# A mixture-of-experts block on one core: weight and gate multiplied in ahead of the scatter, wider slot rows, the last expert passed on by blocks, two queues at the end

### What does this kernel compute?

```python
def _moe(x, Wr, W1, b1, W2, b2):
    ...
    probs_full = jax.nn.softmax(xt @ Wr, axis=-1)
    topv, topi = jax.lax.top_k(probs_full, TOPK)
    topv = topv / jnp.sum(topv, axis=-1, keepdims=True)
    onehot = jax.nn.one_hot(topi, E, dtype=x.dtype)
    rank = jnp.cumsum(onehot, axis=0)
    keep = (rank <= capacity).astype(x.dtype) * onehot
    w = jnp.einsum('tk,tke->te', topv, keep)
    h = jax.nn.gelu(jnp.einsum('td,edf->etf', xt, W1) + b1[:, None, :], approximate=False)
    y = jnp.einsum('etf,efd->etd', h, W2) + b2[:, None, :]
    out = jnp.einsum('te,etd->td', w, y)
    return out.reshape(Bsz, Sl, D)
...
x = x + ga * _L0_attn_ref(h, L0_attn_W_Q, L0_attn_W_K, L0_attn_W_V, L0_attn_W_O)
h = _layernorm(x, axis=-1) * (1 + cb) + sb
x = x + gb * _L0_ffn_ref(h, ...)
return x
```

### What does the change do?

A slot row becomes 260 values wide: row, number, two normalised weights and a spare place, and the batch's 128 gate values. The weights are worked out ahead of the scatter of each batch (for the last batch, of each tile of 128 tokens), and ScalarE copies the gate into the rows. In the expert stage ScalarE multiplies gate by weight for every slot (`gate_rows`: six operations for each expert, behind its GELUs), and VectorE multiplies the biased output by that. The next load into a slot buffer waits for `gate_rows`. The last expert is passed on in five single blocks, each with a PSUM bank of its own, instead of a group of three and one of two. At the end VectorE alone adds the two choices to the residual; SyncE's queue gathers the first choice and stores batches 0 and 2, and ScalarE's queue gathers the second choice and stores batches 1 and 3.

```diff
@@ -24,7 +24,9 @@
 SLOTS = TOPK * CAP
 SB = SLOTS // P
 FC = FF // P
-ROW = D + 4
+
+GATE = D + 4
+ROW = GATE + D
 NOWHERE = 1.0e6
 BIG = -1.0e30
 SCALE = float(DK) ** -0.5
@@ -52,6 +54,12 @@
 OUT_TILES = (range(SB // 2 + 1), range(SB // 2 + 1, SB))
+def out_parts(e):
+
+    parts = OUT_TILES if e < E - 1 else [range(n, n + 1) for n in range(SB)]
+    return [(len(OUT_TILES) * e + i, tiles) for i, tiles in enumerate(parts)]
+
+
 UNIT_BLOCKS = [[(0, 4, 0)], [(1, 4, 0)], [(0, 3, 0), (0, 1, 3 * P)], [(1, 3, 0), (1, 1, 3 * P)], [(0, 2, 0), (1, 2, 2 * P)]]
 UNITS = len(UNIT_BLOCKS)
 BLOCK_AT = {(j, n): (u, col) for u, blocks in enumerate(UNIT_BLOCKS) for j, n, col in blocks}
@@ -68,8 +76,8 @@
 FILL_AT = ((3, 14), (4, 2), (4, 10), (4, 18), (7, 14), (8, 2), (8, 10), (8, 18))
 FILL_PARTS = len(FILL_AT)
-TAIL_CHAIN = {"otr": 0, "ontr": 2, "oproj": 4, "ln2": 6, "norm2": 9, "h2tr": 12, "logit": 14, "rank": 16.9, "send": 17,
-              "gap": 19}
+TAIL_CHAIN = {"otr": 0, "ontr": 2, "oproj": 4, "ln2": 6, "norm2": 9, "h2tr": 12, "logit": 14, "gap": 15.5, "rank": 16.9,
+              "weight": 16.95, "send": 17}
 TAIL_LAG = 3
...
@@ -141,7 +149,7 @@
     tail = [(at + TAIL_LAG * q, (stage, B - 1, q) + ((q + 1,) if stage != "otr" else ()))
             for stage, at in TAIL_CHAIN.items() for q in range(NT)]
-    return items + [it for _, it in sorted(tail)] + [("weight", B - 1)]
+    return items + [("gate", B - 1)] + [it for _, it in sorted(tail)]
 SCHEDULE = schedule()
@@ -199,7 +207,15 @@
         ps_misc = ps[:, HALVES * PAIRS:, :]
         ps_xt = ps[:, 0:2, :].rearrange("p a s -> p (a s)")[:, 0:SLOTS]
         ps_hid = [ps[:, 2 + 2 * i:4 + 2 * i, 0:HALF] for i in range(2)]
-        ps_y = [ps_misc[:, i, 0:len(t) * D].rearrange("p (n d) -> p n d", d=D) for i, t in enumerate(OUT_TILES)]
+        ps_y = ps_misc.rearrange("p i (n d) -> p i n d", d=D)
+
+        def out_ps(e, lo, hi):
+
+
+            if e == E - 1:
+                return ps[:, (HALVES * PAIRS + lo) % (HALVES * PAIRS + MISCB), 0:D].unsqueeze(1)
+            i = lo in OUT_TILES[1]
+            return ps_y[:, i, lo - OUT_TILES[i][0]:hi - OUT_TILES[i][0], :]
         def misc(key):
             return ps_misc[:, MISC_BANK[key], :]
...
@@ -383,6 +400,20 @@
         STORES = 16 * len(PRODUCTS[0])
         STACK_LD = 16 * 2 * HALVES
+
+        def bring_back(queue, k):
+
+            for i in range(2):
+                queue.wait_ge(returned[i], 16 * SB * E // 2)
+            for b in range(B):
+                queue.dma_start(back[b][:, k], back_dram[k * T + b * S:k * T + (b + 1) * S, :]
+                                .rearrange("(n p) d -> p n d", p=P)).then_inc(back_ld[b][k], 16)
+
+        def send_out(queue, first):
+            for b in range(first, B, 2):
+                queue.wait_ge(sum_1, b + 1)
+                queue.dma_start(out[b].rearrange("(n p) d -> p n d", p=P), x_sb[:, b * NT:(b + 1) * NT, :]
+                                ).then_inc(out_st, 16)
         block = ctx.enter_context(nc.Block())
@@ -471,25 +502,15 @@
                 if e + 2 < E:
                     sp.wait_ge(xt_full, e + 1)
                     sp.wait_ge(dst_done, e + 1)
+                    sp.wait_ge(gated_done, e + 1)
                     load_slots(e + 2)
                     sp.wait_ge(w1_done, e + 1)
                     load_w1(e + 2)
                 if e >= 1 and e + 1 < E:
                     sp.wait_ge(y_full, 2 * e)
                     load_w2(e + 1)
-            for i in range(2):
-                sp.wait_ge(returned[i], 16 * SB * E // 2)
-            for b in range(B):
-                for k in range(TOPK):
-                    sp.dma_start(back[b][:, k], back_dram[k * T + b * S:k * T + (b + 1) * S, :]
-                                 .rearrange("(n p) d -> p n d", p=P)).then_inc(back_ld[b][k], 16)
-            for b in range(B):
-                if b % 2:
-                    sp.wait_ge(mix_d, b // 2 + 1)
-                else:
-                    sp.wait_ge(mix_p, b // 2 + 1)
-                sp.dma_start(out[b].rearrange("(n p) d -> p n d", p=P), x_sb[:, b * NT:(b + 1) * NT, :]
-                             ).then_inc(out_st, 16)
+            bring_back(sp, 0)
+            send_out(sp, 0)
             sp.wait_ge(out_st, 16 * B)
...
@@ -617,6 +638,8 @@
                     b, lo, hi = it[1:]
                     pool.wait_ge(slot_done, NT * b + hi)
                     pool.wait_ge(h2_done, NT * b + hi)
+                    pool.wait_ge(weight_done, NT * b + hi)
+                    pool.wait_ge(gate_done, b + 1)
                     pool.wait_ge(zeroed, FILLS)
                     for i in range(lo, hi):
                         for k in range(TOPK):
@@ -625,20 +648,13 @@
                                 h2[b % 2][:, i, :], None, bounds_check=E * SLOTS - 1, oob_is_err=False,
                             ).then_inc(sent[b % 2], 16)
             for e in range(E):
-
-                for n in range(SB):
-                    pool.wait_ge(y_done, 2 * e + (n in OUT_TILES[1]) + 1)
-                    pool.indirect_dma_start(
-                        back_dram[:, :], bass.IndirectOffsetOnAxis(ap=dst[:, e, n:n + 1], axis=0),
-                        y_sb[e % 2][:, n, :], None, bounds_check=TOPK * T - 1, oob_is_err=False,
-                    ).then_inc(returned[e % 2], 16)
-            for b in range(0, B, 2):
-
-                pool.wait_ge(mix_1, b + 1)
-                link(pool.tensor_tensor(mix[:, b], mix[:, b], bc[:, b, 3, :].unsqueeze(1).broadcast_to([P, NT, D]),
-                                        ALU.mult))
-                pool.tensor_tensor(x_sb[:, b * NT:(b + 1) * NT, :], x_sb[:, b * NT:(b + 1) * NT, :], mix[:, b], ALU.add
-                                   ).then_inc(mix_p, 1)
+                for part, tiles in out_parts(e):
+                    pool.wait_ge(y_done, part + 1)
+                    for n in tiles:
+                        pool.indirect_dma_start(
+                            back_dram[:, :], bass.IndirectOffsetOnAxis(ap=dst[:, e, n:n + 1], axis=0),
+                            y_sb[e % 2][:, n, :], None, bounds_check=TOPK * T - 1, oob_is_err=False,
+                        ).then_inc(returned[e % 2], 16)
         @block.tensor
@@ -853,15 +869,16 @@
             def output(e):
                 pe.wait_ge(w2_ld[e % 2], 16 * (e // 2 + 1))
-                for i, tiles in enumerate(OUT_TILES):
-                    if e:
-                        pe.wait_ge(y_done, 2 * (e - 1) + i + 1)
+                for part, tiles in out_parts(e):
+                    if e and part < 2 * (e + 1):
+                        pe.wait_ge(bias_done, part - 1)
                     for n in tiles:
+                        to = out_ps(e, n, n + 1)[:, 0, :]
                         for f in range(FC):
                             if n == 0:
                                 pe.wait_ge(hid_done, FC * e + f + 1)
-                            last = nc.tensor.matmul(ps_y[i][:, n - tiles[0], :], hid[e % 2][:, f, n * P:(n + 1) * P],
-                                                    w2_sb[e % 2][:, f, :], start=(f == 0), stop=(f == FC - 1))
+                            last = nc.tensor.matmul(to, hid[e % 2][:, f, n * P:(n + 1) * P], w2_sb[e % 2][:, f, :],
+                                                    start=(f == 0), stop=(f == FC - 1))
                     last.then_inc(y_full, 1)
             slots(0)
@@ -950,10 +967,30 @@
                 elif kind == "h2tr":
                     cols = slice(it[2] * P, it[3] * P)
                     nc.scalar.copy(h2_t[:, cols], full(it)[:, cols]).then_inc(freed(it), 1)
+                elif kind == "gate":
+                    b = it[1]
+                    act.wait_ge(bc_done, b + 1)
+                    if b >= 2:
+                        act.wait_ge(sent[b % 2], 16 * NT * TOPK * (b // 2))
+                    nc.scalar.copy(h2[b % 2][:, :, GATE:ROW], bc[:, b, 3, :].unsqueeze(1).broadcast_to([P, NT, D])
+                                   ).then_inc(gate_done, 1)
                 elif kind == "gap":
                     b, lo, hi = it[1:]
                     act.wait_ge(gap_done, NT * b + hi)
                     nc.scalar.activation(gap_e[:, b, lo:hi], gap[:, b, lo:hi], ACT.Exp).then_inc(gape_done, hi - lo)
+
+            def gate_rows(e):
+
+                act.wait_ge(xs_ld[e % 2], 16 * (e // 2 + 1))
+                if e >= 2:
+                    act.wait_ge(y_done, 2 * (e - 1))
+                half, edge = CAP // P, CAP % P
+                for n in range(SB):
+                    for k, rows in ((0, slice(0, P if n < half else edge)), (1, slice(0 if n > half else edge, P))):
+                        if (n <= half, n >= half)[k]:
+                            last = nc.scalar.activation(gated[e % 2][rows, n, :], xs[e % 2][rows, n, GATE:ROW], ACT.Copy,
+                                                        scale=xs[e % 2][rows, n, D + 1 + k:D + 2 + k])
+                last.then_inc(gated_done, 1)
```

(74 more changed lines are left out.)

### What does the profiler show before the change?

How to read it: one execution, slowest core, us unless ns; L and a number is a source line. 1 busy time by engine, 2 the same in 40 slices (tenths; PEclk the granted TensorE clock), 3 DMA queues, 4 the chain that set the end, 5 groups by cost and what they waited for, 6 DMA issues and landing times.

```text
span 379.0 us, 6745 instructions
## 1 busy us (share of the span) xinstructions
PE 261.5 (69%) x2526; PEld 163.6 (43%) x2526; DVE 232.2 (61%) x576; ACT 145.6 (38%) x209; POOL 162.0 (43%) x199
## 2 busy tenths in 40 slices
PE   2425729948688867978978988752169999999000
PEld 2112314413245423434444434342059999999000
DVE  5579798837685945876968583186344555521055
ACT  2110024724755626445764346611034333323050
POOL 5360263006900659371405350667300665667522
PEclk9999675969999969799998988985579999999755
DMA  6069207843349241539000003301340344411182
GB/s 180 0 186 159 64 1 203 141 57 128 103 132 164 71 129 63 141 89 168 4 3 29 31 3 92 121 14 37 95 127 2 122 130 143 127 57 40 55 224 84
DMA packets 38464, 35.19 MB, mean 93 GB/s; under 512 B 4379, under 2 KB 34692, under 8 KB 38432
## 3 DMA queue, kind: packets, MB, share of 16 engines
q1 hardware_dynamic: 33856, 24.91, 28.1%
q0 software_dynamic: 3712, 9.07, 7.4%
q10 hardware_dynamic: 864, 0.79, 0.7%
HBM read 18.06 MB, written 16.92 MB: 92 GB/s over the span
## 4 chain that ended last, share of the span: by engine, by line
PE 48%; DVE 19%; issue 10%; ACT 7%; POOL 7%; DMA 5%; SPq 1%; ACTq 1%; POOLq 0%; DVEq 0%
PE ps L863 9%; PE ps L776 8%; PE ps L669 8%; PE ps L849 7%; PE ps L677 4%; DVE mx L1089 4%; PE ps L720 3%; ACT probs L932 3%; PE ps L786 2%; DMA stack_q<-neg_t 2%; ACT probs L967 2%; DMA probs<-back_dram 2%; DVE xhat L1004 1%; POOL rstd L557 1%; PE ps L809 1%
## 5 line engine op out<-in xcount | busy, mean ns | idle before, releaser
L932 ACT ACTIVATE probs<-ps 128x1024 f32<-128x1024 f32 x80 | 81.3, 1024 | 72.1 <-PE ps L677 70.4
L1089 DVE TENSOR_REDUCE mx<-ps 128x2 f32<-128x768 f32 (+1 forms) x96 | 79.3, 862 | 14.6 <-PE ps L677 13.8
L631 POOL DMA_INDIRECT back_dram<-probs,dst x40 | 41.8, 1045 | 46.1 <-DVE probs L1224 33.7
L677 PE MATMUL ps<-halves 64*128 64x128 bf16 (+2 forms) x640 | 52.7, 246 | 0.0
L776 PE MATMUL ps<-probs,v_sb 128*32 128x256 f32 (+3 forms) x512 | 52.0, 483 | 0.7 <-ACT probs L932 0.7
L623 POOL DMA_INDIRECT slot_dram<-h,slot x32 | 32.1, 1004 | 40.1 <-DVE slot L1180 31.5
L669 PE MATMUL ps<-stack_q,stack_k 50*128 50x512 bf16 (+3 forms) x256 | 34.3, 328 | 9.6 <-DMA stack_q<-neg_t 5.2
L967 ACT ACTIVATE probs<-ps,b_t 128x640 f32<-128x640 f32 x32 | 25.3, 795 | 40.2 <-PE ps L849 39.3
L677 PEld LDWEIGHTS ps<-halves 64*128 64x128 bf16 x640 | 31.8, 105 | 16.3 <-issue 5.5
L669 PE MATMUL ps<-stack_k,stack_q 48*128 48x512 bf16 (+3 forms) x256 | 34.9, 335 | 3.8 <-ACT probs L932 3.2
L863 PE MATMUL ps<-rope_s,probs 128*128 128x128 f32 x320 | 37.1, 275 | 0.2 <-ACT probs L967 0.2
(11 more groups left out here) (158 smaller groups left out, 425.5 us busy)
## 6 DMA issues: line engine op xcount, KB each, us to landing
piece_k<-piece SPq DMA_DIRECT2D x24, 128.0 KB
slot_dram<-empty POOLq DMA_DIRECT2D x8, 330.0 KB, 3.7
probs<-slot_dram SPq DMA_DIRECT2D x8, 330.0 KB, 3.6
piece_q<-piece SPq DMA_DIRECT2D x18, 128.0 KB, 2.4
stack_q<-piece_q SPq DMA_DIRECT2D x6, 384.0 KB, 6.1
stack_k<-piece_k SPq DMA_DIRECT2D x6, 384.0 KB, 9.6
back_dram<-empty POOLq DMA_DIRECT2D x8, 256.0 KB, 3.5
rope_c<-in_L_ffn_W SPq DMA_DIRECT2D x8, 256.0 KB, 3.8
```

The lines of the kernel that those rows point to most:

```text
L631: pool.indirect_dma_start(back_dram[:, :], bass.IndirectOffsetOnAxis(ap=dst[:, e, n:n + 1], axis=0), y_sb[e % 2][:, n, :], None, bounds_ch ...
L677: last = nc.tensor.matmul(diagonals, select[r, :], mask[r, 0:n, at:at + hi - lo], start=False, stop=select is bottom, skip_group_check=True)
L932: nc.scalar.activation(probs[:, g % 2, u, :, :], pair(it), ACT.Exp, scale=SCALE).then_inc(exp_done, 1)
L1089: last = nc.vector.tensor_reduce(mx[g % 2][:, :, j, tiles - 1], to[:, :, col:col + tiles * P], AX.X, ALU.max)
```

### How fast was the old version?

| what | us |
|---|---|
| device time, median of 3 runs (380.92 to 384.05) | 383.0 |
| profiled execution: device time | 380.85 |
| profiled execution: span | 379.0 |
| TensorE busy in 284 to 293 us of the span (of 9.00), granted clock 1.00 | 8.99 |
| TensorE busy in 293 to 346 us (of 53), granted clock 1.00 | 52.33 |
| TensorE busy in 264 to 273.5 us (of 9.50), granted clock 0.50 | 0.00 |
| TensorE busy in 276.5 to 280 us (of 3.50), granted clock 0.50 | 2.76 |
| VectorE busy in 358 to 379 us (of 21) | 10.38 |

### Did it help?

New time over old: 1.058, so slower.

The changed kernel took 405.09 us (median of 4 runs, 404.48 to 408.43), the kernel before 383.52 us (median of 4, 380.92 to 385.64). The ratio is 1.058, with a 95% interval of 1.050 to 1.067. The profiled execution has a span of 403.2 us against 379.0.

The account below looks back on a forecast made before the run. TensorE was taken to set the pace in the expert stage. From 383 us: less 5.8 at the end, plus 14.5 and 7.5 for stalls, 2 clock, 1 wider first load, 0.6 weights, gives 402.8; predicted 403 us, range 394 to 414.

Parts of the forecast that it names:

- The stalls: Expert stage: TensorE waits for late slot loads, about 7.5 us at the first reload and 2.9 us five times (14.5 us).
- the landing of the wide rows: Slot loads in the expert stage: rows twice as wide take an estimated 4.5 us to land, from 3.3.
- the six multiplications of 1.9 us: ScalarE behind each expert's GELUs: six multiplications at 0.30 us each, about 1.9 us, which the next slot load awaits.
- The prediction's slack: Expert stage before the change: slot rows are fetched two experts ahead, so their landing of 2.5 to 4.0 us never shows.
- The clock: TensorE behind the first reload's gap: a clock fallen to half costs about 2 us more.
- The 414 us of the range's upper end: Expert stage: the case in which the clock falls at every stall, giving 414 us.
- The end: After the last gather lands: two additions of 0.69 us per batch remain, the last about 1.4 us behind; about 5.8 us saved.
- Two queues for the gathers: Gathers at the end: two queues hardly hasten them, as they move 2 MB in 9 us.
- passing the last expert on by blocks: Last expert's output: passing it on by blocks gains little, since GpSimd is still busy with the expert before.
- The start: Ahead of the experts: the wider first load costs 1 us, the weights ahead of the last scatter 0.6 us.

### Why the forecast of a slower kernel was right, and which term was too small

**The main cause.** The change let the next slot load wait for six multiplications on ScalarE that read the same buffer, behind the expert's GELUs. With a third buffer, and all else as in the changed kernel, the time fell from 405.09 to 377.52 us, below the 383 us of the kernel before. With six such multiplications and the load's wait for them put into the kernel before, and nothing else, it rose to 398.75 us. So the wait is what made the kernel slower. Without it the wider rows and the added work cost the experts' stage 1.0 us (78.5 against 77.5 us). With it the wider rows do count: they land in 4.2 us instead of 3.0, and TensorE's gaps are longer by that.

**The stalls were sized well.** The prediction expected TensorE to wait 7.5 us at the first reload and 2.9 us at five more, 22 us. (Its own terms, 2.9 us to the load's start and 4.5 us to its landing less an output of 4.6 us, give 2.8.) The trace has 7.47 us and 2.70, 2.51, 2.52, 2.77 and 2.62 us, 20.6 us. The estimate of 4.5 us for the landing of the wide rows came out as 4.2, the six multiplications of 1.9 us as 2.09. The prediction's slack, rows fetched two experts ahead, was shorter than that sounds: the last four loads of the kernel before were issued 8.2 us ahead of their transposes, less than one round of 8.87 us, as they stood in SyncE's queue behind a load of W2 that waits for an output.

**The clock was mis-sized.** The prediction charged 2 us for a clock fallen to half behind the first gap, and nothing in its sum for the five short gaps. About 8.6 us were lost:

- Behind four of the five short gaps the clock fell as well. Transposes and hidden layer took 6.12, 6.12, 5.87 and 6.11 us at 0.71 to 0.72 there, and 4.60 us at 1.00 behind the other (the fourth in time, at 347.00 us), which makes 1.52 + 1.52 + 1.27 + 1.51 = 5.8 us.
- Behind the long gap the same work took 5.84 us, 1.2 us more. So the term that the prediction did charge was 0.8 us too large, and the one that it left out was the larger.
- Expert 0, ahead of any gap of the change, was 1.6 us longer (12.38 us from first transposes to the end of its hidden layer, against 10.80), at a clock of 0.50 throughout, where before it rose at 280 us. Why the clock rose so late is not settled. It is not bound to the change: with throw-away transposes in the later gaps, and the same code up to there, expert 0 took 10.85 us.

When TensorE was given throw-away transposes in the gaps, the rounds behind filled gaps ran at 1.00 in 11.58 to 11.91 us, where three of the four had taken 13.05 to 13.10 and one 11.69, and from the first filled gap's end on the stage was 5.4 us shorter. That shows the loss behind the short gaps to be the clock's, beside the stalls. Behind the long gap the filling left 3.25 us idle, and the clock fell there as before (that round 12.96 us against 13.01). The 414 us of the range's upper end had the clock fall at every stall, so this was seen as possible but not put into the sum.

The Trainium skill, page "TensorE: Matmul & The Clock Gate", section "HAM oscillation — how this bites in real kernels", describes a loop in which each tile's wait for data sends the clock down, so that the next tile starts at half rate. The trace agrees that the clock goes down for four of the five short gaps, with a difference in timing: only behind the gap that ended at 307.78 us did the next work start at half rate (granted clock 0.51 over the first 0.98 us). Behind those that ended at 320.88, 333.93 and 358.69 us the clock fell after work had begun again; behind the second of these it was 1.00 for the first 1.07 us and 0.54 over the next 1.50.

**The end saved more than was counted.** The prediction had 5.8 us for the shorter sums. The distance from the last gather's landing to the last sum fell from 7.22 to 1.44 us, which is 5.8 us. But the distance from there to the end of the span fell too, from 4.37 to 2.76 us. The last store is not the reason: it lands 2.3 us after its issue in both. Behind its landing the span goes on for 2.0 us in the kernel before and 0.4 us in the changed one. With a third buffer and the new end the whole distance is 2.7 us, with the late load and the old end 4.4 us, so the saving comes with the new end. Which part of it brings these 1.6 us was not tried.

**Two queues for the gathers brought nothing, as forecast.** The prediction said that they would hardly hasten them. From the first issue to the last landing the eight gathers took 9.41 us after and 9.37 before, though the issuing itself shrank from 5.76 to about 2.1 us. The Trainium skill, page "Trainium Kernel Development and Optimization", section "Key Constraints", says that issuing from several queues saves only the issuing time, as they share the DMA engines; the two durations agree with it.

**Nor did passing the last expert on by blocks.** The prediction had this gain little, since GpSimd would still be busy with the expert before. The last scatter begins 4.8 us after the end of the last output in the kernel before and 4.9 us in the changed one. In the kernel before GpSimd waited once for the last expert's group of three (start us, us, engine, line, operation, count, idle time ahead and what ended it):

```profile
350.76 0.97 POOL L631 DMA_INDIRECT back_dram<-probs,dst  x1 [0.79 <-DVE probs L1224]
```

Ahead of the other four it is idle for 0.30 to 0.31 us, and in the changed kernel for 0.30 us ahead of all five. So the blocks had at most 0.5 us to gain, and the changed kernel does not show it. By itself this part was not tried.

**The start.** The wider first load and the weights ahead of the last scatter were put at 1.6 us; the first transposes came 1.34 us later. That single difference says little, since they start at 273.73 us with a third buffer and at 278.43 us with filled gaps, with the same rows. TensorE's idle time ahead of them says more: 11.20, 11.56 and 11.31 us in the three kernels with wide rows, 10.01 and 9.88 us in the two with narrow ones.

**The sum.** The forecast of 402.8 us lies 19.8 us above its base of 383; the two profiled executions differ by 24.2 us. The clock was charged 6.6 us too little, against 1.4 us too much for the stalls, 1.6 us too little for the saving at the end and 0.3 us too much at the start. About 1 us had no term: in the kernel before each group of transposes starts 0.16 to 0.17 us before the matmuls ahead of it have ended, and six times a wait takes this overlap away. The medians differ by 21.6 us only, as the profiled execution of the kernel before (380.85 us) was faster than its median. So the waits were read rightly, the clock was not, and that 402.8 came so close to 405.09 us is in part luck.

### What carries over to other kernels?

When a new reader is given to a buffer that a prefetch refills, put the reader's end on the timeline of the refill: the load can start only then. Here loads that had been issued 8.2 us ahead of their use, and landed in 3.3 us, came to land 2.5 to 2.8 us late. A further buffer, where it fits, gives the slack back: with a third one the loads were issued 8.2 us ahead again. For a gap that comes back in each round, ask also what the clock may lose behind it: here 1.3 to 1.5 us behind four gaps of five.

### What was not expected of the hardware?

In the changed kernel the granted clock fell behind gaps of 2.70, 2.51, 2.52 and 2.62 us, but not behind the longest of the five short ones, 2.77 us; so the length of the gap alone does not tell. With the wait put into the kernel before, and gaps of 1.42 to 1.70 us, it stayed at 1.00 from 304.07 to 367.30 us. What decides between them is not shown. In three of the four the fall shows late. Behind the gap that ended at 320.88 us in the changed kernel the first stretch still has a clock of 0.85, and the next one 0.50 (stretch, its length, then busy us and count of TensorE, weight loads, VectorE, ScalarE, GpSimd; granted clock; DMA share, above 1 in so short a stretch as the view has it; GB/s):

```profile
320.88:321.70 0.82, 0.82 (x6) 0.82 (x7) 0.00 (x0) 0.00 (x0) 0.52 (x2) 0.85 1.23 367
321.70:323.50 1.80, 1.80 (x8) 1.80 (x8) 1.73 (x3) 0.10 (x1) 1.44 (x2) 0.50 0.22 66
```

So a slow matmul need not stand next to the gap that slowed it.
